# A transformer kernel on one core: another order inside the CROSS2 groups, DVE's statistics moved, and unread identity products on PE

### Which function is being tuned?

```python
# block 0: self attention, cross attention, gated feed-forward, each on a normalized x
x = _attn(_ln(x, g1, b1), _ln(x, g1, b1), Wq1, Wk1, Wv1, Wo1, bo1) + x   # SELF
x = _attn(_ln(x, g2, b2), context, Wq2, Wk2, Wv2, Wo2, bo2) + x          # CROSS
x = _geglu_ff(_ln(x, g3, b3), Wp, bp, Wf, bf) + x                        # GEGLU
# block 1
q = (x @ Wq + bq)...; k = (xf @ Wk + bk)...; v = (xf @ Wv + bv)...       # CROSS2
out = softmax(q @ k.T * SCALE) @ v
out = out @ Wo + bo
h = (out - mu) * rsqrt(var + LN_EPS) * ln_g + ln_b                       # FFN
h = gelu(h @ W1 + b1, approximate=False)
return x + out + h @ W2 + b2
```

### What does the change do?

In CROSS2, PE's order within a group is another one. The second half of the transposes of a group moves from the group's end to the front of the next group; `qk` of the next group comes behind it rather than a group earlier; `x_step` of the group after the next moves ahead of the first half of the transposes; the first half of the value products comes ahead of `wo`. DVE and ACT follow: DVE takes the second maximum ahead of the values and the division, and in the last two CROSS2 groups it does the statistics for FFN first and the normalized rows after the first shift. In SELF and CROSS, DVE's statistics leave the group's front and come, for the third group ahead, between the two `av` copies. PE gets products of the identity matrix with itself whose results nothing reads: 12 rather than 8 ahead of the first transposes and 12 behind them, 8 ahead of the transposes for FFN that lie in CROSS2 groups, and 6 ahead of each half of the transposes in the last CROSS2 group, where the wait for exp now stands behind them. The semaphore counts follow the new order (left out here).

```diff
--- before.py
+++ after.py
@@ -38,7 +38,7 @@
 BANK = 512
 SELF, CROSS, GEGLU, CROSS2, FFN = range(5)
 PHASES = 5
-WARM_UP = 8
+WARM_UP = 12
 WITH_CTX = (CROSS, CROSS2)
 
 
...
@@ -559,6 +558,11 @@
                     pe.wait_ge(dve, cnt.at("dve", Step(p, g, turn, turns), i, kind=kind))
                 return bank
 
+            def keep_warm(bank, n):
+
+                for _ in range(n):
+                    nc.tensor.matmul(bank[:, 0:128], ident[:, :], ident[:, :], start=True, stop=True)
+
             def three(dst, weights, moving, start=True):
 
                 (wh, wr), (mh, mr) = weights, moving
@@ -569,6 +573,8 @@
             def x_step(s, group):
 
                 bank = stage_for(group, "x", s)
+                if group is not None and group.phase == CROSS2 and s.phase == FFN:
+                    keep_warm(bank, 8)
                 pe.wait_ge(normed, cnt.at("normed", s))
                 if s.phase in WITH_CTX:
                     pe.wait_ge(ctx_loaded[s.parity], cnt.at(f"ctx{s.parity}", s))
@@ -700,9 +706,12 @@
 
             def cross2_turn_step(s, t):
 
-                pe.wait_ge(exped, cnt.at("exp", s, t))
                 for c in range(2):
                     bank = stage_for(s, "pt", s, 2 * t + c)
+                    if c == 0 and s.is_group(CROSS2, GROUPS - 1):
+                        keep_warm(bank, 6)
+                    if c == 0:
+                        pe.wait_ge(exped, cnt.at("exp", s, t))
                     for q in range(4):
                         a = 4 * c + q
                         last = nc.tensor.transpose(bank[:, q * 128:(q + 1) * 128],
@@ -815,24 +824,24 @@
 
                     before, last = s.before(), one.phase != CROSS2
                     if before:
+                        cross2_turn_step(before, 1)
+                    if not last:
+                        qk_step(one, s)
+                    if before:
                         cross2_out_step(before, 1)
-                    else:
-                        qk_step(one, s)
                     if not last:
                         v_step(one, s)
+                        x_step(two, s)
                     cross2_turn_step(s, 0)
                     if before:
                         at_step(before, s)
+                    cross2_out_step(s, 0)
+                    if before:
                         wo_step(before, s)
                     if not last:
-                        x_step(two, s)
-                    cross2_out_step(s, 0)
-                    if not last:
                         cross2_scores_step(one, s)
-                    cross2_turn_step(s, 1)
-                    if two.phase == CROSS2:
-                        qk_step(two, s)
-                    if last:
+                    else:
+                        cross2_turn_step(s, 1)
                         p_step(one, s, (0, 1))
                         cross2_out_step(s, 1)
                         x_step(two, s)
@@ -859,9 +868,9 @@
 
             pe.wait_ge(made_ident, 2)
 
-            for _ in range(WARM_UP):
-                nc.tensor.matmul(out0p[:, 0:128], ident[:, :], ident[:, :], start=True, stop=True)
+            keep_warm(out0p, WARM_UP)
             x_step(Step(SELF, 0), None)
+            keep_warm(out0p, WARM_UP)
             proj_step(Step(SELF, 0), None, range(4))
             x_step(Step(SELF, 1), None)
             proj_step(Step(SELF, 0), None, range(4, 8))
@@ -1008,11 +1017,11 @@
                     if not last:
                         p_step(one)
                     exp_step(s, 0)
+                    if not last:
+                        x_step(two)
                     cross2_pt_step(s, 0)
                     if before:
                         at_step(before)
-                    if not last:
-                        x_step(two)
                     exp_step(s, 1)
                     if last:
                         cross2_pt_step(s, 1)
@@ -1185,11 +1194,8 @@
                 three = far(s)
                 if s.phase in (SELF, CROSS):
                     before, last = s.before(), one.phase == GEGLU
-                    if s.is_group(SELF, 0):
-                        ve.wait_ge(loaded_rows[2], 16)
                     if s.is_group(CROSS, 0):
                         ve.wait_ge(loaded_small, 16 * len(VECTORS))
-                    stats_step(two)
                     max_step(s, 0)
                     shift_step(s, 0)
                     max_step(s, 1)
@@ -1207,26 +1213,27 @@
                     av_step(s, 0)
                     if last:
                         p_step(one, (2, 3))
-                        stats_step(three)
+                    stats_step(s.ahead(3))
                     av_step(s, 1)
                     if last:
                         out_step(s)
                         norm_step(three, two)
                 elif s.phase == CROSS2:
                     before, last = s.before(), one.phase != CROSS2
+                    if two.phase == FFN:
+                        stats_step(two)
                     cross2_max_step(s, 0)
                     cross2_shift_step(s, 0, before)
+                    if two.phase == FFN:
+                        norm_step(two, one)
+                    cross2_max_step(s, 1)
                     if not last:
                         p_step(one)
                     if before:
                         cross2_norm_step(before)
-                    cross2_max_step(s, 1)
                     cross2_shift_step(s, 1, before)
                     if before:
                         wo_step(before)
-                    if two.phase == FFN:
-                        stats_step(two)
-                        norm_step(two, one)
                     if last:
                         stats_step(three)
                         cross2_norm_step(s)
@@ -1267,6 +1274,8 @@
             p_step(Step(SELF, 0), range(8))
             ve.wait_ge(high_v, 1)
             rest_step("v", 0, 1)
+            ve.wait_ge(loaded_rows[2], 16)
+            stats_step(Step(SELF, 2))
             each_group(ve, group, looks_far=True)
 
 
```

More of the change, by code:

```diff
@@ L171, in group @@
             last = one.phase != CROSS2
-            if g == 0:
-                self.qk(p, 1)
+            if g > 0:
+                for i in (2, 3):
+                    self.use("pt", p, g - 1, i)
             if not last:
+                self.qk(p, g + 1)
                 self.use("v", p, g + 1)
+                self.x(two.phase, two.first)
             self.tick("scores", (p, g))
@@ L183, in group @@
                 self.use("wo", p, g - 1)
-            if not last:
-                self.x(two.phase, two.first)
-            for i in (2, 3):
-                self.use("pt", p, g, i)
             for name in ("out0", "norm", "atted"):
                 self.tick(name, (p, g))
-            if two.phase == CROSS2:
-                self.qk(p, g + 2)
             if last:
+                for i in (2, 3):
+                    self.use("pt", p, g, i)
                 self.p(one.phase, one.first, (0, 1))
```

### Where does the old version spend its time?

How to read it: one execution, slowest core, us unless ns; L and a number is a source line. 1 busy time by engine, 2 the same in 40 slices (tenths; PEclk the granted TensorE clock), 3 DMA queues, 4 the chain that set the end, 5 groups by cost and what they waited for, 6 DMA issues and landing times.

```text
span 500.6 us, 17564 instructions
## 1 busy us (share of the span) xinstructions
PE 461.1 (92%) x7600; PEld 418.1 (84%) x7600; DVE 370.6 (74%) x652; ACT 278.2 (56%) x505; POOL 194.4 (39%) x218
## 2 busy tenths in 40 slices
PE   5889999999999999999999999979997898949997
PEld 4778889899899898898989889869996776737897
DVE  4679788788788788887888878876866577675572
ACT  4455555654645745657456565464454666635673
POOL 4634552442454354434523344233423222121473
PEclk9989999999999999999999999989999999985899
DMA  7750000000000000000000000000000000000011
GB/s 236 179 157 5 1 3 3 3 3 3 3 2 12 1 11 10 1 12 9 3 10 1 12 9 3 3 1 3 0 8 9 17 10 9 1 0 3 0 39 47
DMA packets 17300, 10.57 MB, mean 21 GB/s; under 512 B 7888, under 2 KB 16272, under 8 KB 17232
## 3 DMA queue, kind: packets, MB, share of 16 engines
q1 hardware_dynamic: 16800, 9.48, 7.0%
q10 hardware_dynamic: 432, 0.07, 0.1%
HBM read 8.50 MB, written 1.05 MB: 19 GB/s over the span
## 4 chain that ended last, share of the span: by engine, by line
PE 79%; DVE 14%; ACT 3%; issue 2%; DMA 1%; POOL 0%; ACTq 0%; DVEq 0%
PE stage L565 11%; PE stage L566 10%; PE stage L567 10%; PE out0p L744 9%; PE scp L697 6%; PE scp L853 6%; PE scp L655 4%; PE out0p L758 4%; PE stage L727 4%; PE scp L727 3%; DVE pr L1122 3%; PE stage L708 3%; DVE mx L1117 3%; DVE veps L1070 2%; PE scp L671 2%
## 5 line engine op out<-in xcount | busy, mean ns | idle before, releaser
L930 ACT ACTIVATE pr<-pr 128x1024 f32<-128x1024 f32 x48 | 50.6, 1055 | 67.1 <-DVE pr L1122 65.8
L1366 POOL TENSOR_TENSOR pr<-pr,rc 128x1024 f32<-128x1024 f32 x32 | 60.3, 1904 | 69.3 <-DVE rc L1152 69.3
L744 PE MATMUL out0p<-wo_of,ot 128*128 128x128 f32 x512 | 65.8, 281 | 0.6 <-issue 0.6
L744 PEld LDWEIGHTS out0p<-wo_of,ot 128*128 128x128 f32 x512 | 59.6, 191 | 3.0 <-issue 0.9
L874 ACT ACTIVATE vt<-stage 64x512 f32<-64x512 f32 x64 | 37.9, 592 | 29.6 <-PE stage L567 28.1
L874 ACT ACTIVATE q_of_heads<-stage 128x512 f32<-128x512 f32 x64 | 34.7, 596 | 21.1 <-PE stage L567 21.0
L1157 DVE COPY vt<-stage 64x512 f32<-64x512 f32 x64 | 44.4, 694 | 2.6 <-PE stage L567 0.6
L1283 POOL TENSOR_TENSOR rstd<-veps,neghalf 128x2 f32<-128x2 f32 x32 | 22.8, 712 | 54.8 <-DVE veps L1070 53.6
L655 PE MATMUL scp<-k_of_heads,q_of_heads 64*64 64x64 f32 x2048 | 38.1, 220 | 4.5 <-issue 3.5
L1096 DVE COPY k_of_heads<-stage 128x512 f32<-128x512 f32 x32 | 22.1, 692 | 26.9 <-PE stage L567 26.9
L1117 DVE TENSOR_REDUCE mx<-scp 128x16 f32<-128x1024 f32 x32 | 39.0, 1217 | 2.9 <-PE scp L655 2.9
(11 more groups left out here) (233 smaller groups left out, 1331.2 us busy)
## 6 DMA issues: line engine op xcount, KB each, us to landing
ctx_in<-in_ctx_dram SPq DMA_DIRECT2D x16, 96.0 KB, 2.0
wo_of<-in_L_xattn_Wo_dram SPq DMA_DIRECT2D x2, 512.0 KB, 9.6
out_dram<-rows SPq DMA_DIRECT2D x8, 128.0 KB, 1.8
rows<-in_x_dram SPq DMA_DIRECT2D x1, 768.0 KB, 9.7
pr<-in_L_xattn_Wq_dram SPq DMA_DIRECT2D x1, 512.0 KB, 4.8
pr<-in_L_xattn_Wk_dram SPq DMA_DIRECT2D x1, 512.0 KB, 6.4
pt<-in_L_xattn_Wv_dram SPq DMA_DIRECT2D x1, 512.0 KB, 7.8
rows<-in_L_xattn_Wq_dram SPq DMA_DIRECT2D x1, 512.0 KB, 8.4
```

The costliest lines, as they stand in the source:

```text
L744: last = nc.tensor.matmul(out0p[:, t * D:(t + 1) * D], ot[:, a // 2, a % 2, t, :], wo_w[s.phase][:, a, :], start=(a == 0), stop=(a == PAIR ...
L930: nc.scalar.activation(pr[t][:, :], pr[t][:, :], ACT.Exp, scale=scale[s.phase]).then_inc(exped, 1)
L1366: nc.gpsimd.tensor_tensor(halves(pr[t][:, :]), halves(pr[t][:, :]), rc[:, t, :, None].to_broadcast([ROWS, H, N]), ALU.mult).then_inc(probs, 1)
```

### How long did it take before?

| | |
|---|---|
| median of 3 runs | 502.99 us (500.62 to 503.19) |
| the profiled execution | time 502.37 us, span 500.6 us |
| mean granted clock of TensorE | 0.969 |
| PE busy | 461.1 us (92%) |
| DVE busy | 370.6 us (74%) |
| ACT busy | 278.2 us (56%) |
| POOL busy | 194.4 us (39%) |
| chain that ended last | PE 79%, DVE 14%, ACT 3%, issue 2%, DMA 1% |

### Did it help?

The edit saved 2.7% of the run time.

The changed kernel takes 488.21 us (median of 4 runs, 486.23 to 491.05) against 502.53 us for the kernel before on the same chip. The ratio is 0.9725, with a 95% interval of 0.966 to 0.9791: 14.3 us less. The profiled execution took 491.05 us, with a span of 489.3 us. It is the slowest of the four, so the traces show a difference of 11.3 us (500.6 against 489.3) where the medians show 14.3.

What follows compares the result with a forecast made beforehand. PE was taken to bound a middle CROSS2 group at about 8.65 us. The terms 4.5 + 5 + 6 + 2.5 - 1 = 17 us came off 502.99, giving 486 us, range 480 to 493.

Steps and rivals of the forecast that it cites:

- the end of CROSS2: Last groups of CROSS2: DVE's part for FFN taken earlier saves about 5 us of standing, a held clock about 6 us.
- 5 + 6 - 1 = 10: End of CROSS2: 5 us of PE standing removed, 6 us from the held clock, less 1 us paid for identity products.
- The identity products: 28 products in PE's waits help hold the clock; some 0.13 us each, most hidden in waits, 1 us paid.
- The middle of CROSS2: Middle groups of CROSS2: the new order lets PE bound a group at about 8.65 us; 4.5 us less over six groups.
- 5 us less of standing: End of CROSS2: taking DVE's part for FFN earlier removes about 5 us in which PE stands.
- 6 us from a clock that holds: End of CROSS2: the clock holds, so of some 18 us at half clock about 6 come back.
- The statistics in SELF and CROSS: Both attention phases: DVE's statistics no longer precede the maximum; a few tenths per group count, 2.5 us in all.
- The start: Kernel's start: changes by nothing that the prediction counts.

### Why the prediction came out as it did

The prediction had 486 us and 17 us less; measured were 488.21 us and 14.3 us less. The direction was right and so was most of the mechanism. That its sum came near is in part luck: the end of CROSS2 gave 5 us where 5 + 6 - 1 = 10 were forecast, and CROSS made up for a part of that, with 4.2 us in the changed kernel's trace where 2.5 were forecast for SELF and CROSS together.

**The main cause is when DVE does the normalizations' work.** With only DVE's two moves on the old kernel (the statistics of SELF and CROSS between the two `av` copies, and FFN's statistics and rows early in the last two CROSS2 groups) the time fell from 500.34 to 491.82 us, a ratio of 0.9811. The first move alone gave 0.9929 (from 500.34 to 497.34 us), the second alone 0.9881 (from 501.06 to 495.08 us). The new order of work in CROSS2 added some 3.5 us, a size that the noise leaves uncertain; in the traces it is 2.9 us. The identity products added nothing that shows: without them the changed kernel took 487.86 us (0.9741 of the kernel before), with them 488.21 (0.9725).

**The middle of CROSS2: the size right, the limit in part.** The forecast was that PE bounds a group at about 8.65 us instead of 9.4. The trace has 8.56 us, with PE busy 11.91 of 12.2 us. PE still waits up to 0.3 us a group for DVE's division, and the chain runs through DVE: two maxima, one shift, the values, the reciprocals and the division take as long as PE's work ahead of `at`, though over the whole group DVE is busy only 8.49 of 12.2 us. Over six groups 4.5 us were forecast. The four groups from 2 to 6 gave 37.6 - 34.2 = 3.4 us, and the first two gave nothing in this trace (19.0 against 18.5 us), since the clock stood at 0.50 for some 7 us in them. Where the clock stood at 1.00 throughout, these two groups took 16.3 us with the new order and 16.9 us with the old one (the kernel before with only the statistics moved): there the new order is worth 0.6 us.

**The end of CROSS2: the step that failed.** Forecast were 5 us less of standing, since PE would no longer wait for FFN's rows, and 6 us from a clock that holds. The end went from 35.4 to 30.3 us, 5 us in all. The standing of 5.0 us ahead of the transposes for FFN did go, and the clock was at 0.50 for some 3.5 us instead of 20. But the sum took the early statistics and rows to be free on DVE, and in the new order they are not: they lie ahead of the second maximum, the values and the division, on the chain that bounds a group, and they meet POOL's masking of the keys and take 2.07 us instead of 0.60. The scores of group 7 began 11.5 us behind those of group 6 (430.4 to 441.9), not 8.56. With PE's old order and the same early rows they began 9.4 us behind, as in any other group, and the kernel's end took 26.1 us, 9.3 us less than before; with both moves of DVE and the old order it was 9.3 and 27.6 us. The clock is the smaller part of the miss: with the statistics of SELF and CROSS put back in front, CROSS2 is the same code as in the changed kernel, its clock stood at 1.00 to the end in the profiled execution, and group 6 to 7 still took 11.1 us and the end 29.2.

**The identity products: wrong.** They were expected to hold the clock and to cost 1 us, with 28 of them at 0.13 us each. A product measured 0.25 us at full clock, as each is two instructions, and 0.48 us at half. Added to the kernel before they made it slower, 505.53 us and 1.0082, with 6.4 us of them on the chain of waits. In the changed kernel 4.9 us of them are on the chain. In the traces the slow stretch at the end is some 3.5 us with them and 7 without, and they cost more than that gave: its end took 30.3 us with them and 29.1 us without. Group 6 to 7 was 1.2 us shorter with them (11.5 against 12.7 us), and what follows up to the last rows 2.4 us longer (18.9 against 16.5).

**The statistics in SELF and CROSS: right alone, larger in the changed kernel's trace.** Forecast were 2.5 us, since PE mostly has other work. Alone the move measured 3.0 us, with an interval of 2 to 5 us; the traces put 1.5 us of it in CROSS and 1.2 us in SELF. Put back in front in the changed kernel the statistics cost 4 us between runs with the same mean clock (490.42 against 486.23 and 486.46 us), and CROSS took 140.6 instead of 135.5 us in the traces. What the move takes away is not the 0.9 us of the statistics but the wait of their last operation for POOL, up to 2.8 us, ahead of the maximum that everything hangs on; with the move it took 0.17 us each time.

**The start:** nothing was counted for it. PE's first transposes of probabilities came at 31.8 us instead of 33.0, but SELF then took 1.3 us longer, so nothing was left. How much of the earlier start the products did is not shown: these transposes came at 31.8 to 32.6 us in the three traces with added products, at 32.5 to 33.0 in the five without. The longer SELF goes with them: 157.1 to 157.6 us in the three traces that have them, 154.8 to 156.4 in the five that have not.

Left open: why SELF takes longer in the traces with the products (one trace of each kernel, and the chain has PE waiting for "issue" there); how much of the loss at the end is the meeting with POOL and how much DVE's place for the rows, as a kernel with the mask later was not tried; and why the clock fell at the beginning of CROSS2 in some traces and not in others.

### What carries over to other kernels?

When a low clock follows a stretch in which PE stands, look first for the engine that made it stand: taking a late DVE step ahead of the chain was worth 6 us here (501.06 to 495.08 us), filler products in front of PE's waits were worth nothing or a loss, since PE takes them in program order, and work that is ready stands behind them. Count what a filler costs from a trace: here one product was two instructions and 0.25 us, not 0.13. Place small DVE operations on SBUF where POOL is idle, and look at the longest of a group, not at its median: over the whole kernel before 0.17 us was the median and 2.8 us the longest. And when a group is shortened until the chains of two engines are equally long, as here at 8.56 us, work put into such a chain is paid for: DVE's early rows cost nothing at 9.4 us a group (9.4 us with them) and 2.9 us at 8.56 (11.5 us with them).

### What did the runs show of the hardware that was not expected?

- Two DVE operations with scalars from SBUF took 2.07 to 2.10 us when POOL's operation of 1.89 us had begun first, and 0.60 us when it had not; POOL's then took 2.01 us.
- The granted clock at the beginning of CROSS2 was 1.00 throughout in two traces and at 0.50 for 3 to 7 us in the others. Between two kernels with the same code there, and the same gap of PE of 1.56 us, it was worth 2.7 us (16.27 against 18.96 us).
- A 128x128 fp32 product is two PE instructions in the trace, a transpose of the same size one: six unread identity products took 2.86 us at half clock and 1.53 us at full, and eight transposes 1.90 and 1.02 us.
- Without the products the mean granted clock of the changed kernel was 0.979 and its time 487.86 us; with them it was 0.986 or 0.993 and the time 488.21 us. A higher clock that fillers bring is no gain by itself.
